# A second norm on ScalarE, and columns spread into rows by one transpose and four shuffles

### What does this kernel compute?

```python
h = relu(layernorm(x))                       # per row, over 512
q = einsum('c,bcn->bn', wq, h); k = einsum('c,bcn->bn', wk, h)
s = q[:, None, :] + k[:, :, None]
att = softmax(where(s > 0, s, 0.01 * s), axis=-1)
x = x + relu(adj @ einsum('bcn,bmn->bcm', h, att) + bm[None, :, None])
h = relu(layernorm(x))
z_l, z_g = h @ W_lang.T, h @ W_grav.T
A_l = relu(zn @ zn.T) * not_eye              # zn = z_l / its row lengths
A_g = exp(-d2 / (2 * sigma**2)) * not_eye    # d2 = squared distances of rows of z_g
K = w_l * row_stochastic(A_l * adj) + (1 - w_l) * row_stochastic(A_g * adj)
x = x + (K @ (h @ W_V.T)) @ W_O.T
```

### What was edited?

The second norm of turns 1 to 3 goes from VectorE (`tensor_scalar`, two tiles) to ScalarE (`second_norm`, with a shift column that VectorE makes), placed between the two copies of the mixed nodes. In turn 0 one tile stays on VectorE, as before. The lengths in turns 1 to 3, and r and the inverse sums in turn 1, go by a widened tile, one transpose and four shuffles. GpSimd widens the lengths, ScalarE r, VectorE the inverse sums. VectorE then reads the rows of the lengths from SBUF, and ScalarE's two copies of rows in turn 1 fall away. The length's rows of the last graph (turn 4) stay with `spread`.

```diff
                                             ALU.pow).then_inc(cols_made, 1)
+                    if t != LAST_B:
+                        pool.wait_ge(cols_made, b_count)
+                        pool.wait_ge(sq_made[1], b_count)
+                        nc.gpsimd.tensor_copy(wide_len[:, :].rearrange("p (g n) -> p g n", n=DT),
+                                              cols[:].unsqueeze(1).to_broadcast([P, P // DT, DT])).then_inc(
+                            wide_len_made, 1)
...
                     act.wait_ge(qk_off_made, a_count)
-                    if a < 2:
+                    if a < 1:
                         nc.scalar.activation(att_r[:], k_pos[:], ACT.Exp, scale=SLOPE - 1.0).then_inc(r_made, 1)
...
-                def rows_copy():
-
-                    act.wait_ge(r_rows_ready, a_count)
-                    nc.scalar.activation(r_rows[:], bank[:, r_bank(a), :], ACT.Copy).then_inc(r_rows_copied, 1)
-
                 if has_b:
...
                     if t == 1:
-                        rows_copy()
                         fold_high_part((0, 3))
...
                     weight_high(0, 1)
+                def second_norm(row_tiles):
+
+                    act.wait_ge(shift2_made, a_count)
+                    for ct in row_tiles:
+                        last = nc.scalar.activation(normed2[:, ct, :], x2[:, a % 2, ct, :], ACT.Relu,
+                                                    scale=rstd2[:, ct:ct + 1], bias=shift2[:, ct:ct + 1])
+                    last.then_inc(normed_made, 1)
+
                 def inverse_rows():
...
                 if has_a:
-                    if t < 2:
+                    if t == 0:
                         inverse_rows()
...
                     fold_move((1,))
-                    act.wait_ge(shift2_made, 1)
-                    nc.scalar.activation(normed2[:, 1, :], x2[:, 0, 1, :], ACT.Relu, scale=rstd2[:, 1:2],
-                                         bias=shift2[:, 0:1]).then_inc(normed_made, 1)
+                    second_norm((1,))
                 if t >= LAST_A and has_b:
...
                     mixed_copy(b, 0)
+                if t == LAST_A:
+                    second_norm(range(CT))
                 if has_b and t != LAST_B:
...
                             mixed_copy(b, ct)
+                        if t < LAST_A and ct == 0:
+                            second_norm(range(CT))
                 if has_a and t > 0:
...
                         dve.wait_ge(r_rows_ready, 1)
-                    elif a > 1:
+                    else:
                         dve.wait_ge(r_rows_ready, a_count)
...
                                              AX_X).then_inc(sum_cols_made, 1)
-                        dve.wait_ge(sum_cols_made, max(a, 2 * a - 2))
-                    if a < 2:
-                        nc.vector.reciprocal(inv_cols[:], bank[:, 3, 0:DT] if a == 0 else sum_cols[:]).then_inc(
-                            inv_cols_made, 1)
+                        dve.wait_ge(sum_cols_made, 2 * a - 1)
+                    if a == 0:
+                        nc.vector.reciprocal(inv_cols[:], bank[:, 3, 0:DT]).then_inc(inv_cols_made, 1)
                         return
                     nc.vector.reciprocal(inv_cols[:], sum_cols[:]).then_inc(sum_cols_made, 1)
-                    dve.wait_ge(sum_cols_made, 2 * a - 1)
+                    dve.wait_ge(sum_cols_made, 2 * a)
                     nc.vector.tensor_copy(wide, inv_cols[:].unsqueeze(1).to_broadcast([P, P // DT, DT])).then_inc(
...
                         dve.wait_ge(wvo_split, DT)
-                    if t > 1:
+                    if t > 0:
                         dve.wait_ge(inv_rows_ready, a_count)
...
                     dve.wait_ge(rstd2_made, a_count)
+                    nc.vector.scalar_tensor_tensor(out=shift2[:], in0=mv2[:, :, 0], scalar=-1.0, in1=rstd2[:],
+                                                   op0=ALU.mult, op1=ALU.mult).then_inc(shift2_made, 1)
                     if t == 0:
-                        nc.vector.scalar_tensor_tensor(out=shift2[:], in0=mv2[:, 1, 0:1], scalar=-1.0, in1=rstd2[:, 1:2],
-                                                       op0=ALU.mult, op1=ALU.mult).then_inc(shift2_made, 1)
-                    for ct in range(1 if t == 0 else CT):
-                        last = nc.vector.tensor_scalar(normed2[:, ct, :], x2[:, a % 2, ct, :], mv2[:, ct, 0:1],
-                                                       rstd2[:, ct:ct + 1], ALU.subtract, ALU.mult)
-                    last.then_inc(normed_made, 1)
-                    if t == 0:
+                        nc.vector.tensor_scalar(normed2[:, 0, :], x2[:, 0, 0, :], mv2[:, 0, 0:1], rstd2[:, 0:1],
+                                                ALU.subtract, ALU.mult).then_inc(normed_made, 1)
                         norm_low(n)
...
                     dve.wait_ge(rows_ready, b_count)
-                    rows = bank[:, rows_bank(b), :].rearrange("p (k c) -> p k c", k=2)
+                    if t == LAST_B:
+                        rows = bank[:, rows_bank(b), :].rearrange("p (k c) -> p k c", k=2)
+                    else:
+                        shuffle_rows(len_rows, bank[:, rows_bank(b), 0:P], len_rows_made)
+                        dve.wait_ge(len_rows_made, b_count)
+                        rows = len_rows[:, :].rearrange("p (k c) -> p k c", k=2)
                     nc.vector.scalar_tensor_tensor(
...
                         pe.wait_ge(ah_split[1], a_count)
-                    if a < 2:
+                    if a == 0:
                         spread(bank[:, r_bank(a), :], att_r, r_rows_ready)
...
                     pe.wait_ge(inv_cols_made, a_count)
-                    if a < 2:
+                    if a == 0:
                         spread(bank[:, 3, :], inv_cols, inv_rows_ready)
...
-                    pe.wait_ge(cols_made, b_count)
-                    pe.wait_ge(sq_made[1], b_count)
-                    spread(bank[:, rows_bank(b), :], cols, rows_ready)
+                    if t == LAST_B:
+                        pe.wait_ge(cols_made, b_count)
+                        pe.wait_ge(sq_made[1], b_count)
+                        spread(bank[:, rows_bank(b), :], cols, rows_ready)
+                    else:
+                        pe.wait_ge(wide_len_made, b_count)
+                        turned_rows(bank[:, rows_bank(b), 0:P], wide_len, rows_ready)
                     if t == LAST_B:
```

More of the change, by code:

```diff
@@ L100, in program @@
         wide_cols = sb("wide_cols", [P, P])
+        wide_len = sb("wide_len", [P, P])
+        len_rows = sb("len_rows", [P, D])
         wide = wide_cols[:, :].rearrange("p (g n) -> p g n", n=DT)
@@ L116, in program @@
         rstd2 = sb("rstd2", [P, CT])
-        shift2 = sb("shift2", [P, 1])
+        shift2 = sb("shift2", [P, CT])
         ht_hi = sb("ht_hi", [P, 2, DT, C], F32R)
@@ L235, in program @@
         cols_made = sem("cols_made")
+        wide_len_made = sem("wide_len_made")
         rows_ready = sem("rows_ready")
+        len_rows_made = sem("len_rows_made")
         relu_made = sem("relu_made")
```

### Where does the old version spend its time?

The page is one execution under the profiler, slowest core; times in us unless marked ns, Lnnn a source line. Parts: engine busy times, 40 slices in busy tenths (PEclk is TensorE's granted clock), DMA queues, the critical chain, the costliest instruction groups (busy, mean ns, idle before and its releaser), DMA issues.

```text
span 166.8 us, 2884 instructions; the slowest of 8 cores (165.5 to 166.8 us)
## 1 busy us (share of the span) xinstructions
PE 161.2 (97%) x1081; PEld 145.3 (87%) x1081; DVE 142.5 (85%) x371; ACT 85.4 (51%) x149; POOL 22.3 (13%) x40
## 2 busy tenths in 40 slices
PE   6999899999999999999999999999999999999993
PEld 6987688899988988999889889998899899997862
DVE  1869999789999999999999899969999997338983
ACT  4368927896987513362971435455125345441410
POOL 1300627141040013003000040000001300002000
PEclk9999999999999999999999999999999999999999
DMA  5897530540000030000003000000030000000015
GB/s 147 218 310 250 157 118 2 170 144 6 0 0 0 4 126 0 0 4 2 0 0 130 0 0 0 4 0 0 0 126 6 0 0 4 0 0 0 0 63 189
DMA packets 3324, 9.08 MB, mean 54 GB/s; under 512 B 496, under 2 KB 752, under 8 KB 3312
## 3 DMA queue, kind: packets, MB, share of 16 engines
q1 hardware_dynamic: 3168, 8.91, 16.7%
q10 hardware_dynamic: 144, 0.00, 0.0%
HBM read 6.82 MB, written 2.10 MB: 53 GB/s over the span
## 4 chain that ended last, share of the span: by engine, by line
PE 77%; DVE 9%; DMA 8%; ACT 2%; SPq 2%; issue 1%
PE bank L263 14%; PE bank L264 14%; PE bank L265 14%; DMA x<-in_w_fold 8%; PE bank L1119 7%; PE bank L1278 5%; PE bank L1287 4%; PE bank L1279 4%; PE bank L1245 4%; PE bank L1244 4%; PE bank L1146 1%; PE bank L1148 1%; DVE y_gram L845 1%; PE bank L1137 1%; DVE lang_grav L849 1%
## 5 line engine op out<-in xcount | busy, mean ns | idle before, releaser
L263 PE MATMUL bank<-ht_hi,w_lo 128*128 128x256 f32 x120 | 33.9, 283 | 0.0
L264 PE MATMUL bank<-ht_lo,w_hi 128*128 128x256 f32 x120 | 33.3, 277 | 0.0
L265 PE MATMUL bank<-ht_hi,w_hi 128*128 128x256 f32 x120 | 33.3, 277 | 0.0
L263 PEld LDWEIGHTS bank<-ht_hi,w_lo 128*128 128x128 f32 x120 | 22.6, 189 | 0.1
L264 PEld LDWEIGHTS bank<-ht_lo,w_hi 128*128 128x128 f32 x120 | 22.6, 188 | 0.1
L265 PEld LDWEIGHTS bank<-ht_hi,w_hi 128*128 128x128 f32 x120 | 22.5, 188 | 0.0
L545 ACT ACTIVATE z_hi<-bank 128x512 fp32r<-128x512 f32 x16 | 9.4, 587 | 12.1 <-PE bank L265 12.1
L1245 PE MATMUL bank<-z_half,z_hi 128*128 128x256 f32 x64 | 14.7, 276 | 0.0
L1244 PE MATMUL bank<-z_lo,z_hi 128*128 128x256 f32 x64 | 14.7, 276 | 0.0
L405 POOL TENSOR_TENSOR rstd<-var,minus_half 128x2 f32<-128x2 f32 x7 | 5.8, 823 | 62.0 <-DVE var L1052 61.8
L258 DVE TENSOR_TENSOR z_lo<-bank,z_hi 128x512 fp32r<-128x512 f32 x16 | 10.9, 684 | 3.2 <-ACT z_hi L545 3.1
(11 more groups left out here) (201 smaller groups left out, 412.0 us busy)
## 6 DMA issues: line engine op xcount, KB each, us to landing
xs<-in_x SPq DMA_DIRECT2D x3, 512.0 KB, 5.8
y_gram<-in_w_fold SPq DMA_DIRECT2D x2, 512.0 KB, 8.8
y_gram<-in_w_lang_t SPq DMA_DIRECT2D x2, 512.0 KB, 5.7
out_x<-x SPq DMA_DIRECT2D x2, 512.0 KB, 2.6
out_x<-x SPq DMA_DIRECT2D x3, 256.0 KB, 2.1
xs<-in_x SPq DMA_DIRECT2D x2, 256.0 KB, 3.2
lang_grav<-in_w_fold SPq DMA_DIRECT2D x1, 512.0 KB, 10.4
x<-in_w_fold SPq DMA_DIRECT2D x1, 512.0 KB, 12.6
```

The source lines that it names most:

```text
L263: nc.tensor.matmul(dst, lhs_lo, rhs_hi, start=(begins and n == 0), stop=False)
L264: nc.tensor.matmul(dst, lhs_hi, rhs_lo, start=False, stop=False)
L265: last = nc.tensor.matmul(dst, lhs_hi, rhs_hi, start=False, stop=(ends and n == len(pairs) - 1))
```

### How fast was the old version?

| | |
|---|---|
| three runs | 168.44, 168.68, 190.31 us, median 168.68 us |
| the profiled execution | 168.75 us, span 166.8 us on its slowest core (165.5 to 166.8) |
| granted TensorE clock | 0.998 to 1.000 on every core |
| busy, share of the span | PE 97%, PEld 87%, DVE 85%, ACT 51%, POOL 13% |
| chain that ended last | PE 77%, DVE 9%, DMA 8%, ACT 2% |
| second norm in turn 1 | statistics end 60.2 us, norm 62.41 to 63.41 us, TensorE's transposes of it from 63.88 us |
| start of the turn of y in turn 1 on TensorE | 57.47 us |
| transpose of q's partial maximum in turn 2 on TensorE | 71.27 us |

### What was expected?

TensorE was taken to set the time, with VectorE as full in turn 1 and feeding it; 3.3 us of new waits less 1.0 us saved gave about 2.2 us slower, predicted 170.6 us, 168.0 to 172.4 us likely.

### Did it help?

The edit cost 2.1% of the run time.

The changed kernel takes 172.43 us (median of 6 runs, 172.26 to 173.03). Against the runs of the kernel before on the same chip (168.44 to 169.79 us) the ratio is 1.0213, with a 95% interval of 1.0177 to 1.0249: about 3.6 us slower. The slowest profiled core's span grew from 166.8 to 170.7 us, at a granted TensorE clock of 0.999 to 1.000 on every core, so the clock has no part in it.

The account below looks back on a forecast made before the run.

Parts of the forecast that it names:

- four transposes are 0.44 us on TensorE, fifteen 1.6 us: Turns 1 to 3: 15 transposes removed from TensorE at five places are worth about 1.6 us, four costing 0.44 us.
- the wait swallows what is saved: Turn 1: the 0.65 us saved on TensorE is lost in its wait for the message scaling.
- TensorE stands about 1.5 us: Turn 1, turn of y: about 2.0 us more VectorE work before the message scaling, against 0.5 us in hand.
- ScalarE's 1.5 us for the norm: Second norm on ScalarE, VectorE giving up 1.00 us: adds about 0.7 us before turn 1's transposes, 0.3 us in turn 3.
- about 0.4 us in each: Ends of turns 1 and 2: length shuffles delay q's partial maximum, which has no slack, by about 0.4 us each.
- 3.3 us less 1.0 us: New waits 1.5 + 0.7 + 0.3 + 0.8 us, less 0.33 us a turn saved by the lengths; net given as 2.2 us slower.
- The way to the other side that was named: Turn 1: ScalarE, freed of two 0.6 us copies, answers earlier, VectorE's waits shrink; 1.6 us saved, kernel at 167.1 us.

### Why was the prediction right in direction and too small?

The measured outcome, 1.0213 (3.6 us slower, where 2.2 us was forecast), has two main causes of the same kind: VectorE got shuffles where it had no time left, and TensorE waits for it. The shuffles of r and of the inverse sums in turn 1 cost 2.1 us when put in alone (ratio 1.0125), and the shuffles of the lengths 1.75 us when put in alone (ratio 1.0103). Moving the second norm alone cost nothing (0.9995). The three ratios together make 1.022. That it is VectorE's time, two experiments show: eight shuffles whose result nobody reads, put into turn 1 of the kernel before, cost 1.3 us; twelve, in the place of the lengths' shuffles of turns 1 to 3, cost 1.2 to 1.9 us in the traces of the eight cores, and 2.7 us by the times of the runs.

Turns are measured below on core 3, from TensorE's transpose of q's partial maximum to that of the lengths (turn 1), and then from one transpose of the lengths to the next.

- Forecast: four transposes are 0.44 us on TensorE, fifteen 1.6 us, and in turn 1 the wait swallows what is saved. The removal took place (15 instructions fewer), and it did not make the kernel faster anywhere. With the change in turn 1 alone the turn takes 28.29 us against 26.05, with six transposes fewer in it.
- Forecast: VectorE gets about 2.0 us more ahead of the message scaling, and TensorE stands about 1.5 us. The mechanism held, the size was too small. The time from q's transpose to the turn of y grew from 18.79 to 20.66 us, by 1.87 us, and with the shuffles of turn 1 alone the whole turn grew by 2.24 us. It was forecast as one wait at the turn of y; it came as three, 0.67 us at the sum of attention, 0.43 us at the low part of attention and 0.39 us (0.51 us on core 6) at the turn of y, because VectorE was late at each of its deliveries.
- Forecast: ScalarE's 1.5 us for the norm add 0.7 us in turn 1 and 0.3 us in turn 3. ScalarE took 1.52 us. Alone it made those turns 0.38 and 0.34 us longer, and turn 1 of the changed kernel is 0.39 us longer than with its shuffles alone (28.68 against 28.29 us). Right for turn 3, about half of the forecast in turn 1. What I left out is that the same move gave 0.49 us back in turn 2, so that the norm was neutral.
- The step that failed is the lengths: "about 0.4 us in each" of turns 1 and 2, nothing for the third set in turn 3, less 0.33 us a turn for the transposes, which made them a gain of 0.2 us. Measured alone they cost 1.75 us. On cores 0 to 3 turns 2 to 4 were 1.4 to 2.0 us longer with them alone; with the 1.0 us saved put back, each set cost TensorE 0.8 to 1.0 us, nearly all of the 0.97 us that VectorE spends on it, and not 0.4. The prediction gives no working for the 0.4. I had set the second norm's 1.0 us that VectorE was rid of against the 0.9 us of shuffles. That time was not there to be spent: between the two stands a wait for ScalarE's copy of the mixed nodes, which TensorE times.
- The sum has a slip: 3.3 us less 1.0 us is 2.3 us and not 2.2, and 170.6 us adds it to the fastest run of the kernel before (168.44 us). From the median, 168.68 us, it gives 171.0 us, still about 1.5 us too little.

Where the shuffles of the lengths went in, VectorE had been nearly as full as ahead of the message scaling in turn 1 (8.60 of 8.70 us). Two stretches of the kernel before, from behind the spread of the lengths to the next turn's partial maximum of q (VectorE busy 6.08 of 6.25 us and 4.95 of 5.12 us):

```profile
core 6: us, PE busy (x) PEld busy (x) DVE busy (x) ACT busy (x) POOL busy (x), PEclk, DMA share, GB/s
64.80:71.05 6.25, 6.04 (x53) 5.83 (x52) 6.08 (x24) 2.53 (x6) 0.00 (x0) 1.00 0.00 0
100.54:105.66 5.12, 5.12 (x46) 5.12 (x45) 4.95 (x22) 2.01 (x5) 0.00 (x0) 1.00 0.00 0
```

VectorE's timeline of turn 2 in the changed kernel (core 6) shows what became of the norm's time. VectorE had finished early, then stood 1.14 us for ScalarE's copy, and the shuffles came behind the wait. Before, the wait at this place was 0.23 us; with the norm alone moved it was 1.08 us, with the lengths alone 0.30 us (both on core 3).

```profile
99.96 0.69 DVE L262 TENSOR_TENSOR u_lo<-bank,u_hi 128x512 fp32r<-128x512 f32 x1
101.79 0.69 DVE L262 TENSOR_TENSOR u_lo<-bank,u_hi 128x512 fp32r<-128x512 f32 x1 [1.14 <-ACT u_hi L526]
102.40 1.28 DVE L844 SCALAR_TENSOR_TENSOR ht_lo<-bank,ht_hi 128x512 fp32r<-128x512 f32 x2
103.60 0.01 DVE L823 LOAD_MASK_SELECT len_rows<-bank  x1
...
104.57 0.69 DVE L1102 SCALAR_TENSOR_TENSOR lang_grav<-y_gram,len_rows 128x512 f32<-128x512 f32 x1
...
108.35 0.16 DVE L890 TENSOR_REDUCE q_part<-qk 128x1 f32<-128x4 f32 x1
```

From the first shuffle to the first reader of its rows 0.97 us pass (103.60 to 104.57), and q's partial maximum lands at 108.51 us, which is what TensorE was waiting for (0.73 us, its transpose at 108.57 us). The last set of shuffles, in turn 3, has the same effect in turn 4, which I had priced at nothing: there TensorE waited 0.34 us for VectorE's low part of z, and the turn is at least 0.4 us longer on every core.

With r and the inverse sums of turn 1 spread by four transposes again, the changed kernel was still 2.4 us slower than before (1.0142), and in the trace as slow as with the lengths alone (2.26 and 2.30 us above before on core 3). TensorE waited for q's partial maximum as long with the norm moved (0.68 and 0.74 us) as without (0.65 and 0.74 us): the norm's relief paid for none of the shuffles.

The way to the other side that was named, ScalarE answering sooner because two copies of 0.6 us are gone from it, did not come about: in turn 1 VectorE waited for ScalarE's message tile 0.19 us (0.20 us before).

On the shuffles the Trainium skill bears twice, in "VectorE: DVE Perf Modes". Its perf-mode tier table gives `STREAM_SHUFFLE` the lowest mode alone, about 2400 ns for 2048 elements, from which 128 elements are an estimated 150 ns; here one stood 300 ns in the trace and the next began after 210 ns. Its section on the TRN2 errata says that the latency is exposed between instructions, so that many small tiles pay it each, and advises tiles of 512 elements or more. That is said of instructions that read SBUF. The shuffles whose result nobody reads took SBUF as their source and agree with it: they began 0.205 us apart, where the estimate for the elements alone is 0.15 us. The real ones read PSUM and began 0.21 us apart. One instruction of 512 elements in place of four was not run.

### What carries over to other kernels?

Work taken from an engine that is 97% busy can cost more than it saves if it is handed to an engine that feeds it with no time in hand: 1.6 us of transposes were traded for five sets of shuffles of 0.97 us on VectorE, and the kernel became 3.6 us slower. Read the receiving engine's row in just the stretch that receives, and in every such stretch (8.60 of 8.70, 6.08 of 6.25 and 4.95 of 5.12 us busy), not its share of the span (85%), and look for the next thing that the other engine waits for from it. Time freed on an engine pays for later work on it only if no wait lies between the two: here 1.0 us freed became 0.9 us more of waiting.

### What did the runs show of the hardware?

- Four transposes of 128 columns take TensorE 0.44 us in the chain, 0.11 us apiece, while each shows 0.27 us in the timeline. The spread by transposes thus takes about half the time on its engine that four shuffles take on theirs (0.84 us, and 0.97 us to the first reader).
- GpSimd's broadcast copy of the lengths into 128x128 took 0.29 us. In turn 2 of the changed kernel it ended at 100.21 us, 1.6 us ahead of TensorE's transpose of it (101.83 us); in turn 1, with the lengths alone changed, at 63.75 us, 0.05 us ahead of it.
- TensorE's matmuls of 256 columns follow each other, for dozens in a row, at one of two spacings, 0.113 or 0.118 us, at a granted clock of 1.00 in both. The kernel before has both: on core 3, 12 of the 99 in turn 1 and 41 of the 122 in turn 2 are at the slower one. In turn 1 of the changed kernel 68 to 99 of the 99 are, on every core; the turn takes 28.68 or 28.69 us whichever of these it is. In turn 4 the slower spacing costs time: on cores 0, 1, 3, 5 and 7, with 67 to 119 matmuls at it, the turn takes 20.66 to 20.68 us, on cores 2, 4 and 6, with six, 20.40 us. Up to about 0.3 us of a turn, and of the 3.6 us, goes with it, on some cores. Its cause is open.
